# Second graph convolution of a graph network: gathers that accumulate in place of a vector addition

## The chip, the cores and the metric

The kernel runs on one core of one Trainium2 chip. The metric is the device time of one execution in microseconds (us), the median of the executions timed. The core's engines are TensorE (PE), VectorE (DVE), ScalarE (ACT), GpSimd (POOL) and SyncE (SP). They run side by side and meet through semaphores, and 16 DMA engines move the data.

## What is computed

`x` has 100,000 rows of 64 numbers; `src` and `dst` are 50,000 edges, ordered by `dst`. Two edge convolutions come first, then a graph network of two graph convolutions. The part that matters here, cut from the reference:

```
def gcn_conv(x, src, dst, deg_inv_sqrt, W, b):
    h = x @ W
    norm = deg_inv_sqrt[src] * deg_inv_sqrt[dst]
    msg = h[src] * norm[:, None]
    out = jax.ops.segment_sum(msg, dst, num_segments=x.shape[0])
    return out + b
...                       # every node also has an edge to itself
h = relu(gcn_conv(x, src, dst, deg_inv_sqrt, W1, b1))
out = relu(gcn_conv(h, src, dst, deg_inv_sqrt, W2, b2))
```

## The kernel before

The edges are cut into NG = 98 groups of 512 (K = 4 times 128 partitions). The program is a row of stages, and between two stages the engines meet at a barrier. The last stage is the second graph convolution (the functions `gcn2` of the engines) with one step for each group, taken from the last group to the first.

In a step the kernel needs, for the source node of every edge, what the first convolution collected there. That is a sum over the source node's incoming edges (a row of the DRAM table `ag`, picked by the index `eidx`) plus the node's own scaled row `hs` (in the DRAM table `hss`, in the order of the edges). A step n works so, with buffer j = n mod 4:

- SP loads three slabs of 128 KB each: `HSL[j]` from `hss` (line 509), `E2L[j]` from `e2` (line 512) and `AL[j]` from `ag` (line 515). Each has four buffers and waits for DVE to be done with its buffer, four steps back. The load of `HSL` waits for DVE's addition.
- POOL gathers rows of `ag` into the tile `AG[j]`, a view of `GF[j]`: four indirect DMAs of 128 rows of 256 bytes, issued by the helper `gather` on line 538. Then, for group n - 4, it scatters finished rows to the output: four indirect DMAs, line 611. The first waits for DVE's addition four steps back, the second for DVE's last instruction on that group.
- DVE (`q_source`, then `q_dst`, `q_scan_`, `q_normal`, `q_final`) waits for both the gather and the load, adds `AG[j]` and `HSL[j]` into `ZA` (line 1217), copies four columns into `ZS` (line 1220), and multiplies `ZA` into `ZS` (line 1222). Line 1279 writes the finished rows of group n - 2 into `XD`, and ends DVE's step n. So what step n of DVE finishes is scattered in step n + 2 of POOL.
- PE turns `ZS`, multiplies by both weight matrices, and ACT moves results out of PSUM.

POOL reaches this stage without a barrier: it waits for the stores of `ag` (semaphores s_aw) and begins to gather, while SP and DVE wait at the barrier. Steps 0 to 3 of POOL hold gathers alone, so that its first scatter stands behind 20 gathers.

Of the kernel before, what the change touches and what calls it, by code (L numbers as in the profile page):

```python
# [10 lines left out]
P = 128  # L11
N, E, C, HID = 100000, 50000, 64, 128
K = 4
# [9 lines left out]
CB = C + 1  # L23
# [18 lines left out]
def build(nc, x, src, dst, W1a, b1a, W1b, b1b, gamma1, beta1, W2a, b2a, W2b, b2b, gamma2, beta2,  # L42
# [27 lines left out]
    with ExitStack() as ctx:  # L70
# [37 lines left out]
        G = [t[:, :].rearrange("p (k h c) -> p k h c", h=2, c=XW) for t in GF]  # L108
        G2 = [t[:, 0:2 * K * C].rearrange("p (k h c) -> p k h c", h=2, c=C) for t in GF]
        E2G = [t[:, 0:K * C].rearrange("p (k c) -> p k c", c=C) for t in GF]  # L110
        AG = E2G
        bn = sb("bn", [P, 8])
        a1, c1, bias2 = sb("a1", [P, 1]), sb("c1", [P, 1]), sb("bias2", [P, 1])
        diag = sb("diag", [C, 2, C])
# [56 lines left out]

        def tiles_gcn2(tile, many):
            return (many(4, "HSL", [P, K, C]), many(4, "E2L", [P, K, C]),
                    many(4, "AL", [P, K, C]), many(2, "ZA", [P, K, C]), many(2, "ZS", [P, K, CB]),
                    many(2, "ZT", [CB, GE]), many(2, "HT", [P, GE]), many(2, "TQ", [C, GE]), many(2, "MQ", [P, GE]),
                    many(2, "DT", [P, K, C]), many(4, "XI", [P, K, C]), many(2, "xcd", [P, K, C]), many(2, "sqd", [P, K, C]),
                    many(2, "lnd", [P, 5, K]), many(2, "HD", [P, K, C]), many(2, "SD", [P, K, C]), many(2, "ZD", [P, K, CB]),
                    many(2, "ZTD", [CB, GE]), many(2, "HTD", [P, GE]), many(2, "OU", [P, K, C]), many(2, "OV", [P, K, C]))

        (HSL, E2L, AL, ZA, ZS, ZT, HT, TQ, MQ, DT, XI, xcd, sqd, lnd, HD, SD, ZD, ZTD, HTD, OU,  # L180
         OV) = phase(tiles_gcn2)

        bank = [ctx.enter_context(nc.psum_tensor(f"bank{b}", [P, GE], F32)) for b in range(8)]
# [80 lines left out]
            "q_dst_turned", "q_dst_copied", "q_dst_hidden", "q_dst_relu", "q_dst_gt", "q_dst_gt_copied", "q_rows", "q_scattered")  # L264

        def q_src_at(n, part):
            return 2 * n + {"sum": 1, "z": 2}[part]

        def q_row_at(n, part):
            return 6 * n + {"scaled": 1, "added": 2, "x1": 3, "sum": 4, "mean": 5, "xc": 6}[part]  # L270
# [7 lines left out]
        def need(eng, s, value):  # L278
            if not (isinstance(value, int) and value <= 0):
                eng.wait_ge(s, value)  # L280
# [31 lines left out]
        def rev(n):  # L312
            return NG - 1 - n
# [8 lines left out]
        def cell(t, g, *more):  # L322
            return t[(slice(None), bass.ds(g, 1)) + more].rearrange("p a k -> p (a k)")
# [10 lines left out]
        def _(sp):  # L334
# [168 lines left out]
            def gcn2():  # L503
                def step(n, j, rounds):
                    if outside(n):
                        return
                    need(sp, q_src, q_src_at(n - 4, "sum"))
                    held(sp)
                    sp.dma_start(HSL[j][:, :, :].rearrange("p k c -> p (k c)"), slab(hss_g, rev(n))).then_inc(q_hl[j], 16)
                    need(sp, q_row, q_row_at(n - 4, "scaled"))  # L510
                    held(sp)
                    sp.dma_start(E2L[j][:, :, :].rearrange("p k c -> p (k c)"), slab(e2_g, rev(n))).then_inc(q_ld[j], 16)
                    need(sp, q_nrm, q_nrm_at(n - 4, "sum"))
                    held(sp)
                    sp.dma_start(AL[j][:, :, :].rearrange("p k c -> p (k c)"), slab(ag_g, rev(n))).then_inc(q_ld[j], 16)

                run4(sp, step)
                sp.wait_ge(q_sc, 16 * NG * K)
# [17 lines left out]
        def _(pool):  # L536
            def gather(dest, table, index, landed):
                pool.indirect_dma_start(out=dest, out_offset=None, in_=table[:, :],  # L538
                                        in_offset=bass.IndirectOffsetOnAxis(ap=index, axis=0)).then_inc(landed, 16)
# [61 lines left out]
            for n in range(NG + 4):  # L601
                j = n % 4
                if n < NG:
                    need(pool, q_src, q_src_at(n - 4, "sum"))
                    for k in range(K):
                        gather(AG[j][:, k, :], ag, eidx[:, NG - 1 - n, 1, k:k + 1], q_g[j])
                if n >= 4:
                    m = n - 4
                    pool.wait_ge(q_fin, q_fin_at(m, "out"))
                    for k in range(K):  # L610
                        pool.indirect_dma_start(  # L611
                            out=out[:, :], out_offset=bass.IndirectOffsetOnAxis(ap=sidx[:, NG - 1 - m, k:k + 1], axis=0),
                            in_=XD[:, NG - 1 - m, k * C:(k + 1) * C], in_offset=None, bounds_check=N - 1, oob_is_err=False,
                        ).then_inc(q_sc, 16)
# [175 lines left out]
        def _(dve):  # L790
# [104 lines left out]
            def wide(ap, c=C):  # L895
                return ap.unsqueeze(2).to_broadcast([P, ap.shape[1], c])
# [315 lines left out]

            def q_source(n, j, rounds):
                s = j % 2
                dve.wait_ge(q_hl[j], 16 * rounds)
                dve.wait_ge(q_g[j], 64 * rounds)
                dve.tensor_tensor(ZA[s][:, :, :], AG[j][:, :, :], HSL[j][:, :, :], ALU.add).then_inc(q_src, 1)  # L1217
                need(dve, q_T, n - 1)
                held(dve)
                dve.tensor_copy(ZS[s][:, :, C:CB].rearrange("p k a -> p (k a)"), cell(diss, rev(n), slice(None)))  # L1220
                dve.wait_ge(q_src, q_src_at(n, "sum"))
                dve.tensor_tensor(ZS[s][:, :, 0:C], ZA[s][:, :, :], wide(cell(diss2, rev(n), slice(None))), ALU.mult).then_inc(q_src, 1)

            def q_dst(n, j, rounds):
                s = j % 2
# [315 lines left out]
```

## Time and profile before

| | us |
|---|---|
| median of three runs | 3682.73 |
| lowest and highest of them | 3681.87, 3684.89 |
| the profiled execution, its own time | 3676.15 |
| its span, first to last instruction | 3674.3 |
| the last stage in it, from POOL's first gather of `ag` on | 1052.9 |

The profile is one execution. Each instruction stands in it with its start and duration, and idle time is put down to what ended it. "issue" means time in which an engine waited for nothing that the profile shows. The durations on POOL of an indirect DMA are the time in which POOL writes the transfer's descriptors. The transfer itself runs on the DMA engines and lands later.

### The profile page before, as it was taken

The page shows a single profiled execution, that of the slowest core. Times are in us where ns is not written, and L with a number is a line of the kernel's source. Part 1 is how long each engine was busy: PE and PEld are TensorE (multiplying, and loading weights), DVE is VectorE, ACT ScalarE, POOL GpSimd, SP SyncE. Part 2 cuts the span into 40 slices and gives each one's busy share as a digit, 9 for nine tenths or more (in the row PEclk, how much of TensorE's full clock was granted, in tenths as well). Part 3 has the DMA queues.
Part 4 walks back from the last instruction along what each step waited for, and adds up shares of the span by engine and source line. Part 5 has one row for each costly group of instructions (what it writes and reads, how often), then busy time and mean ns, then how long its engine had stood idle before and what let it go on. Part 6 is the DMA issues. An engine that isn't in the chain of part 4 may idle for free.

```text
span 3674.3 us, 53138 instructions
## 1 busy us (share of the span) xinstructions
PE 2439.9 (66%) x9456; PEld 1159.6 (32%) x9456; DVE 2738.9 (75%) x6770; ACT 1360.3 (37%) x2699; POOL 2485.8 (68%) x2459
## 2 busy tenths in 40 slices
PE   6961125566656666646777777777678878778876
PEld 2211112222223333323333333333334444444443
DVE  7995566777767777778887788887677777777775
ACT  0004533333323333334444444444343433333333
POOL 5777777777757777755555555555377777777776
PEclk9985556666666666666555555555676666665666
DMA  1119944444444544434434343444322232222221
GB/s 40 25 25 313 333 132 118 127 125 121 128 107 72 78 77 77 78 75 105 105 102 102 102 101 103 103 102 103 87 64 60 60 62 58 60 60 57 57 57 21
DMA packets 329944, 347.30 MB, mean 95 GB/s; under 512 B 115174, under 2 KB 222488, under 8 KB 329874
## 3 DMA queue, kind: packets, MB, share of 16 engines
q1 hardware_dynamic: 254608, 272.44, 23.2%
q0 software_dynamic: 75264, 74.16, 16.1%
q14 instruction: 56, 0.46, 0.0%
q8 instruction: 14, 0.23, 0.0%
q10 hardware_dynamic: 2, 0.00, 0.0%
HBM read 194.46 MB, written 155.75 MB: 95 GB/s over the span
## 4 chain that ended last, share of the span: by engine, by line
POOL 26%; issue 17%; PE 16%; DVE 8%; ACT 3%; DMA 1%; DVEq 0%; ACTq 0%; POOLq 0%; SPq 0%
POOL GF L538 19%; POOL out L611 7%; PE bank L1457 4%; PE bank L1466 4%; PE bank L1438 3%; PE bank L1451 2%; PE bank L1444 2%; DVE HN L1158 2%; ACT HTN L737 1%; ACT sqs L718 1%; ACT lnn L721 1%; DVE lnn L1155 1%; DMA GF<-ag,eidx 1%; DVE lnn L1170 0%; DVE OB L1165 0%
## 5 line engine op out<-in xcount | busy, mean ns | idle before, releaser
L538 POOL DMA_INDIRECT GF<-e,eidx x784 | 770.7, 983 | 263.4 <-issue 212.7
L611 POOL DMA_INDIRECT out<-XD,sidx x392 | 413.7, 1055 | 130.6 <-issue 116.9
L538 POOL DMA_INDIRECT XD<-in_x,gidx x392 | 389.8, 994 | 151.1 <-issue 126.2
L538 POOL DMA_INDIRECT GF<-xx,gidx x392 | 403.6, 1030 | 119.4 <-issue 119.4
L538 POOL DMA_INDIRECT GF<-ag,eidx x392 | 381.7, 974 | 146.1 <-issue 118.9
L595 POOL TENSOR_TENSOR X<-X,bnrow 128x512 f32<-128x512 f32 x98 | 124.4, 1269 | 369.4 <-DMA X<-in_x 369.3
L1438 PE MATMUL bank<-ident,HN 128*128 128x128 f32 x392 | 107.2, 428 | 184.8 <-DVE HN L1158 184.8
L1324 PE MATMUL bank<-ident,HP 128*128 128x128 f32 x196 | 54.6, 434 | 243.8 <-DVE HP L905 243.8
L1308 PE MATMUL bank<-ohc,ohp 128*128 128x392 bf16 x784 | 196.5, 337 | 28.0 <-DVE ohc L847 22.2
L1505 PE MATMUL bank<-ident,ZD 128*65 128x128 f32 x392 | 103.9, 416 | 150.0 <-DVE ZD L1267 150.0
L1466 PE MATMUL bank<-HTN,gw 128*64 128x512 f32 x392 | 152.3, 867 | 74.4 <-ACT HTN L737 74.4
L1457 PE MATMUL bank<-ZTN,gw 64*128 64x512 f32 x392 | 201.5, 1126 | 0.0
L1515 PE MATMUL bank<-HTD,gw 128*64 128x512 f32 x196 | 188.7, 1065 | 0.0
L1513 PE MATMUL bank<-HT,gw 128*64 128x512 f32 x196 | 188.7, 1065 | 0.0
L847 DVE TENSOR_SCALAR ohc<-iota_h,hpc 128x784 bf16<-128x784 f16 x392 | 174.8, 446 | 0.2 <-issue 0.2
L737 ACT ACTIVATE HTN<-bank,cols 128x512 f32<-128x512 f32 x196 | 124.1, 684 | 137.4 <-PE bank L1457 137.4
L1499 PEld LDWEIGHTS bank<-both,MQ 128*128 128x128 f32 x784 | 150.4, 268 | 77.5 <-issue 74.2
L1385 PE MATMUL bank<-A,Wb 128*128 128x512 f32 x196 | 162.1, 922 | 1.4 <-ACT A L662 1.3
L1343 PE MATMUL bank<-ident,FL 128*64 128x128 bf16 x1568 | 108.6, 278 | 63.7 <-DVE acc L1024 59.2
L1217 DVE TENSOR_TENSOR ZA<-GF,HSL 128x256 f32<-128x256 f32 x98 | 41.6, 425 | 145.8 <-DMA GF<-ag,eidx 141.5
L1493 PE MATMUL bank<-ZT,gw1a 65*128 65x512 f32 x196 | 149.6, 856 | 0.9 <-ACT ZT L763 0.9
L1332 PEld LDWEIGHTS bank<-ident,flags 128*128 (+1 forms) x784 | 61.8, 121 | 276.5 <-issue 276.0
(240 smaller groups left out, 6422.1 us busy)
## 6 DMA issues: line engine op xcount, KB each, us to landing
xx<-xxt SPq DMA_DIRECT2D x98, 272.0 KB, 4.3
e<-MT SPq DMA_DIRECT2D x196, 128.0 KB
xt<-in_x SPq DMA_DIRECT2D x97, 256.0 KB, 4.6
X<-in_x SPq DMA_DIRECT2D x97, 256.0 KB, 3.8
out<-OB SPq DMA_DIRECT2D x97, 256.0 KB, 3.1
hdp<-HDT SPq DMA_DIRECT2D x49, 256.0 KB, 3.6
xs<-GF SPq DMA_DIRECT2D x98, 128.0 KB
m1p<-M SPq DMA_DIRECT2D x49, 256.0 KB, 2.4
```

The costliest lines, as they stand in the source:

```text
L538: pool.indirect_dma_start(out=dest, out_offset=None, in_=table[:, :], in_offset=bass.IndirectOffsetOnAxis(ap=index, axis=0)).then_inc(land ...
L611: pool.indirect_dma_start(out=out[:, :], out_offset=bass.IndirectOffsetOnAxis(ap=sidx[:, NG - 1 - m, k:k + 1], axis=0), in_=XD[:, NG - 1 - ...
L737: act.activation(HTN[:, half, :], pH[half][:, :], ACT.Relu, bias=cols[:, GB1:GB1 + 1]).then_inc(s_hr, 1)
L847: dve.tensor_scalar(ohc[i][:, :], iota_h[:, :], hpc[:, 1, bass.ds(t, 1)], None, ALU.is_equal).then_inc(s_oh, 1)
L1308: last = pe.matmul(bank[half][:, 0:HB], ohp[i][:, :], ohc[i][:, half * HB:(half + 1) * HB], start=first and i == 0, stop=final and i == 3)
L1385: pe.matmul(pU2[:, :], Wb[ph][:, :], A1[:, :], start=True, stop=True).then_inc(c_u2, 1)
L1438: last = pe.transpose(pZT[:, r * P:(r + 1) * P], HN[t][:, 2 * r:2 * r + 2, :].rearrange("p r c -> p (r c)"), ident[:, :])
L1457: pe.matmul(pH[half][:, :], gw1[half * C:(half + 1) * C, :], ZTN[t][half * C:(half + 1) * C, :], start=True, stop=True).then_inc(s_hm, 1)
L1466: last = pe.matmul(pG[half * C:(half + 1) * C, :], gw2[:, :], HTN[:, half, :], start=True, stop=True)
L1499: last = pe.matmul(pO[:, k * C:(k + 1) * C], MQ[u][:, k * P:(k + 1) * P], both[:, :], start=True, stop=True)
L1513: pe.matmul(pGT[0:C, :], gw2[:, :], HT[s][:, :], start=True, stop=True).then_inc(q_gt, 1)
L1515: pe.matmul(pGT[C:P, :], gw2[:, :], HTD[t][:, :], start=True, stop=True).then_inc(q_gd, 1)
```

## The change

The tile `ZA` and the view `AG` go. POOL's gathers of `ag` now name `HSL[j]` as their destination, with an addition as their operation, so the DMA engines add the gathered row onto what SP has loaded there. So each gather must come after the load: POOL waits for the load's semaphore instead of DVE's addition. DVE no longer adds; it waits for the gathers alone and multiplies `HSL[j]` into `ZS`. The semaphore q_src counts one step each group instead of two, and SP's load of `HSL` waits for that multiplication.

```diff
@@ tiles of the stage
-                    many(4, "AL", [P, K, C]), many(2, "ZA", [P, K, C]), many(2, "ZS", [P, K, CB]),
+                    many(4, "AL", [P, K, C]), many(2, "ZS", [P, K, CB]),
@@
         def q_src_at(n, part):
-            return 2 * n + {"sum": 1, "z": 2}[part]
+            return n + {"z": 1}[part]
@@ SP
-                    need(sp, q_src, q_src_at(n - 4, "sum"))
+                    need(sp, q_src, q_src_at(n - 4, "z"))
                     held(sp)
                     sp.dma_start(HSL[j][:, :, :].rearrange("p k c -> p (k c)"), slab(hss_g, rev(n))).then_inc(q_hl[j], 16)
@@ POOL
                 if n < NG:
-                    need(pool, q_src, q_src_at(n - 4, "sum"))
+                    pool.wait_ge(q_hl[j], 16 * (n // 4 + 1))
                     for k in range(K):
-                        gather(AG[j][:, k, :], ag, eidx[:, NG - 1 - n, 1, k:k + 1], q_g[j])
+                        pool.indirect_dma_start(out=HSL[j][:, k, :], out_offset=None, in_=ag[:, :],
+                                                in_offset=bass.IndirectOffsetOnAxis(ap=eidx[:, NG - 1 - n, 1, k:k + 1], axis=0),
+                                                compute_op=ALU.add).then_inc(q_g[j], 16)
@@ DVE
             def q_source(n, j, rounds):
                 s = j % 2
-                dve.wait_ge(q_hl[j], 16 * rounds)
                 dve.wait_ge(q_g[j], 64 * rounds)
-                dve.tensor_tensor(ZA[s][:, :, :], AG[j][:, :, :], HSL[j][:, :, :], ALU.add).then_inc(q_src, 1)
                 need(dve, q_T, n - 1)
                 held(dve)
                 dve.tensor_copy(ZS[s][:, :, C:CB].rearrange("p k a -> p (k a)"), cell(diss, rev(n), slice(None)))
-                dve.wait_ge(q_src, q_src_at(n, "sum"))
-                dve.tensor_tensor(ZS[s][:, :, 0:C], ZA[s][:, :, :], wide(cell(diss2, rev(n), slice(None))), ALU.mult).then_inc(q_src, 1)
+                dve.tensor_tensor(ZS[s][:, :, 0:C], HSL[j][:, :, :], wide(cell(diss2, rev(n), slice(None))), ALU.mult).then_inc(q_src, 1)
```

The order of instructions on POOL where the last stage begins, before. The names in brackets are the semaphores that a row waits for: agg_stored are the stores of `ag`, q_src_step is DVE's count in `q_source`, q_final_step its count in `q_final`.

```order
L538 DMA GF<-ag,eidx 128x64 [waits agg_stored1,agg_stored0]
L538 DMA GF<-ag,eidx 128x64 x15
L538 DMA GF<-ag,eidx 128x64 [waits q_src_step]
L538 DMA GF<-ag,eidx 128x64 x3
L611 DMA out<-XD,sidx 100000x64 [waits q_final_step]
L611 DMA out<-XD,sidx 100000x64 x3
L538 DMA GF<-ag,eidx 128x64 [waits q_src_step]
```

The same place on POOL in the changed kernel. hs_loaded0 to hs_loaded3 are the loads of the four `HSL` buffers.

```order
L605 DMA HSL<-ag,eidx 128x64 [waits hs_loaded0,agg_stored1,agg_stored0]
L605 DMA HSL<-ag,eidx 128x64 x3
L605 DMA HSL<-ag,eidx 128x64 [waits hs_loaded1]
L605 DMA HSL<-ag,eidx 128x64 x3
L605 DMA HSL<-ag,eidx 128x64 [waits hs_loaded2]
L605 DMA HSL<-ag,eidx 128x64 x3
L605 DMA HSL<-ag,eidx 128x64 [waits hs_loaded3]
L605 DMA HSL<-ag,eidx 128x64 x3
L605 DMA HSL<-ag,eidx 128x64 [waits hs_loaded0]
L605 DMA HSL<-ag,eidx 128x64 x3
L612 DMA out<-XD,sidx 100000x64 [waits q_final_step]
```

The number and the places of the gathers are the same. The first sixteen were behind the stores of `ag` alone, and now each group of four is behind its load as well.

The start of DVE's first step in the stage, before:

```order
L1210 TENSOR_TENSOR diss<-diss 128x392 [waits dst_dis,phase_ended]
L1217 TENSOR_TENSOR ZA<-GF,HSL 128x256 [waits agg_gathered0,hs_loaded0,q_dis2]
L1220 COPY ZS<-diss 128x4
L1222 TENSOR_TENSOR ZS<-ZA,diss 128x4x64 [waits q_src_step]
L1227 TENSOR_TENSOR DT<-E2L,bnrow 128x256 [waits dst_rows_loaded0]
```

And in the changed kernel:

```order
L1211 TENSOR_TENSOR diss<-diss 128x392 [waits dst_dis,phase_ended]
L1219 COPY ZS<-diss 128x4 [waits q_dis2,agg_gathered0]
L1220 TENSOR_TENSOR ZS<-HSL,diss 128x4x64
L1225 TENSOR_TENSOR DT<-E2L,bnrow 128x256 [waits dst_rows_loaded0]
L1227 TENSOR_TENSOR DT<-DT,XD 128x256 [waits q_row_step]
```

One instruction of each step is gone, and with it a wait of DVE for itself. The rest of the step keeps its order.

## Rows read from the trace of the kernel before

**Rows 1.** The page: busy time, share of span and instructions by engine.

```profile
PE 2439.9 (66%) x9456; PEld 1159.6 (32%) x9456; DVE 2738.9 (75%) x6770; ACT 1360.3 (37%) x2699; POOL 2485.8 (68%) x2459
```

**Rows 2.** The chain that ended last, shares by line, from 2700 us on.

```profile
by line: POOL GF L538 32.6%; issue 32.3%; POOL out L611 26.2%; DMA GF<-ag,eidx 2.1%; DVE MQ L1246 0.5%; POOLq L611 0.5%; PE bank L1499 0.4%; DVE OV L1276 0.3%; DVE DT L1229 0.3%; DVE HD L1260 0.3%; DVE XD L1279 0.3%; DVE XI L1231 0.3%; DVE 
```

**Rows 3.** Groups by line, last stage: busy us, mean ns, idle before, its releasers.

```profile
L611 POOL DMA_INDIRECT out<-XD,sidx x392 | 413.7, 1055 | 130.6 <-issue 116.9 <-DVE XD L1279 13.7
L538 POOL DMA_INDIRECT GF<-ag,eidx x392 | 381.7, 974 | 146.1 <-issue 118.9 <-DMA ag<-MTG 26.9 <-DVE XD L1279 0.3
...
L1217 DVE TENSOR_TENSOR ZA<-GF,HSL 128x256 f32<-128x256 f32 x98 | 41.6, 425 | 145.8 <-DMA GF<-ag,eidx 141.5 <-DMA HSL<-hss 4.3
```

**Rows 4.** Timeline of POOL, two steps: start, duration, instruction, idle time before.

```profile
3119.16 0.94 POOL L538 DMA_INDIRECT GF<-ag,eidx  x1 [0.30 <-issue]
...
3141.35 1.02 POOL L611 DMA_INDIRECT out<-XD,sidx  x1 [0.31 <-issue]
```

**Rows 5.** Timeline of DVE in the same steps.

```profile
3121.95 0.42 DVE L1217 TENSOR_TENSOR ZA<-GF,HSL 128x256 f32<-128x256 f32 x1 [1.29 <-DMA GF<-ag,eidx]
3122.57 0.42 DVE L1222 TENSOR_TENSOR ZS<-ZA,diss 128x256 f32<-128x256 f32 x1
...
3130.30 0.42 DVE L1279 SCALAR_TENSOR_TENSOR XD<-OV,XI 128x256 f32 x1 [0.25 <-DVE OV L1276]
```

**Rows 6.** Instructions of lines 538 and 611: duration ns min/median/max, first and last start.

```profile
L538 POOL DMA_INDIRECT GF<-ag,eidx x392: 940/954/1237, 2621.4 to 3637.5; - x196
...
L611 POOL DMA_INDIRECT out<-XD,sidx x392: 982/1022/1276, 2656.0 to 3665.6; - x196
```

**Rows 7.** Timeline of POOL and DVE two steps earlier, beside DVE's addition.

```profile
3100.60 1.00 POOL L611 DMA_INDIRECT out<-XD,sidx  x1 [0.30 <-issue]
3101.04 0.43 DVE L1217 TENSOR_TENSOR ZA<-GF,HSL 128x256 f32<-128x256 f32 x1 [1.65 <-DMA GF<-ag,eidx]
```

**Rows 8.** DMA queues, 2700 to 3600 us: packets, MB, share of 16 engines.

```profile
q0 software_dynamic: 21824, 19.55, 15.4%
q1 hardware_dynamic: 36864, 33.57, 13.1%
```

**Rows 9.** Timeline of the stage's start, POOL, DVE and SP.

```profile
2621.37 0.96 POOL L538 DMA_INDIRECT GF<-ag,eidx  x1 [26.89 <-DMA ag<-MTG]
...
2625.14 0.94 POOL L538 DMA_INDIRECT GF<-ag,eidx  x1 [0.30 <-issue]
...
2626.12 0.34 SPq L509 DMA_DIRECT2D HSL<-hss  x1
...
2630.86 0.43 DVE L1217 TENSOR_TENSOR ZA<-GF,HSL 128x256 f32<-128x256 f32 x1 [4.29 <-DMA HSL<-hss]
2631.20 0.16 DVE L1220 COPY ZS<-diss 128x4 f32<-128x4 f32 x1
2631.32 0.42 DVE L1222 TENSOR_TENSOR ZS<-ZA,diss 128x256 f32<-128x256 f32 x1
...
2637.28 0.42 DVE L1217 TENSOR_TENSOR ZA<-GF,HSL 128x256 f32<-128x256 f32 x1
...
2646.02 0.42 DVE L1217 TENSOR_TENSOR ZA<-GF,HSL 128x256 f32<-128x256 f32 x1
...
2655.97 1.17 POOL L611 DMA_INDIRECT out<-XD,sidx  x1 [9.47 <-DVE XD L1279]
```

**Rows 10.** Tile HSL, whole run: DMA to landing, us min/median/max.

```profile
DMA to landing us min/median/max: 1.9/2.0/4.7
```

**Rows 11.** Timeline of the end, POOL and DVE.

```profile
3637.50 0.94 POOL L538 DMA_INDIRECT GF<-ag,eidx  x1 [0.30 <-issue]
...
3640.51 0.42 DVE L1217 TENSOR_TENSOR ZA<-GF,HSL 128x256 f32<-128x256 f32 x1 [1.48 <-DMA GF<-ag,eidx]
...
3656.55 0.98 POOL L611 DMA_INDIRECT out<-XD,sidx  x1 [2.09 <-DVE XD L1279]
...
3665.55 0.98 POOL L611 DMA_INDIRECT out<-XD,sidx  x1 [0.30 <-issue]
```

More of the change, by code:

```diff
@@ L110, in build @@
         E2G = [t[:, 0:K * C].rearrange("p (k c) -> p k c", c=C) for t in GF]
-        AG = E2G
         bn = sb("bn", [P, 8])
@@ L178, in tiles_gcn2 @@
                     many(2, "ZTD", [CB, GE]), many(2, "HTD", [P, GE]), many(2, "OU", [P, K, C]), many(2, "OV", [P, K, C]))
-        (HSL, E2L, AL, ZA, ZS, ZT, HT, TQ, MQ, DT, XI, xcd, sqd, lnd, HD, SD, ZD, ZTD, HTD, OU,
+        (HSL, E2L, AL, ZS, ZT, HT, TQ, MQ, DT, XI, xcd, sqd, lnd, HD, SD, ZD, ZTD, HTD, OU,
          OV) = phase(tiles_gcn2)
```

## The prediction

> **What bounds the kernel now.** The page's busy shares come first, and they mislead: VectorE is the busiest engine with 75% [rows 1], so an edit that takes an instruction off it looks like a gain. Read the stage instead. The chain that ended last, in the last stage, is POOL: 32.6% gathers, 26.2% scatters, and 32.3% "issue", which in the rows of POOL is a fixed 0.30 us ahead of every indirect DMA [rows 2, 4]. The groups of the stage give the step as a sum: four gathers of 974 ns, four scatters of 1055 ns and eight gaps of 0.30 us (118.9 + 116.9 us over 392 + 392) are 10.5 us [rows 3]. The timeline gives the same: from the first scatter at 2655.97 to the last gather at 3637.50 lie 93 steps, 981.5 / 93 = 10.55 us [rows 9, 11]. So POOL has no slack in these 93 steps. It writes descriptors without a break.
>
> DVE has slack. Before its addition it stood idle for 141.5 us in the 98 steps, 1.4 us each, until the gather landed [rows 3]. When nothing keeps it waiting, at the stage's start, a step of DVE takes 8.7 to 9.0 us (2637.28 to 2646.02, and to the next) against POOL's 10.55 [rows 9]. How late may DVE be? The gather that starts at 3119.16 is the last of step n; DVE's step n begins at 3121.95 and writes its rows of n - 2 until 3130.72. POOL scatters these in step n + 2, at 3141.35. The slack is 10.6 us [rows 4, 5].
>
> **What the change removes.** 98 additions of 425 ns, 41.6 us [rows 3], and a wait of DVE for itself: from the start of the addition to that of the multiplication it is 0.62 us in the middle of the stage and 0.46 at its start [rows 5, 9]. In the 93 steady steps all of it lies inside DVE's wait. DVE begins when the gather lands, and then waits 0.6 us longer for the next. It is worth nothing there. What hides it is POOL's step of 10.55 us; were POOL below 9 us, it would be worth up to 98 x 0.62 = 61 us. It counts only where DVE leads: in the first two steps and at the end.
>
> **What it moves: the start.** POOL enters the stage at 2621.37 and gathers at once, since it only waits for the stores of ag. The load of HSL leaves SP at 2626.12, after the barrier, and DVE finds it landed at 2630.86, 4.7 us later; the gathers had landed before [rows 9]. Now the first gather must wait for that load, so I put it at 2630.9, 9.5 us late. This hardly costs 9.5 us, because POOL idles 9.47 us before its first scatter. But DVE now waits for a load and a gather in a row. Four gathers take 3.8 us to the start of the last (2621.37 to 2625.14) [rows 9], and that one lands 2.8 to 3.0 us after its start by the steady rows (3119.16 to 3121.95, 3637.50 to 3640.51) [rows 4, 5, 11]. DVE's copy into ZS then stands at 2630.9 + 3.8 + 2.9 = 2637.6 instead of 2631.20 [rows 9], 6.4 us late. Steps 1 and 2 each give back 0.46. POOL's first scatter follows at 2656.0 + 6.4 - 0.9, 5.5 us late. The 20 gathers ahead of it take 25 us from 2630.9, to 2656, and are no later than that. From there on POOL sets the pace, so the 5.5 us stay to the end. Its bounds: 4.0, if the load lands sooner because no gathers share the DMA engines with it, and 7.0, if the first gathers land slowly among the loads of the first four steps. SP's other loads, E2L and AL, keep their order behind that of HSL and are no later: they wait for nothing new.
>
> **The wait that is added** to every gather, the load of its buffer, costs nothing in the steady steps. SP issues the load for step n + 4 when DVE has finished with the buffer in step n, now 0.6 us later than before, and it lands in 2.0 us at the median, 4.7 at most [rows 10]. POOL wants it four steps later, some 30 us on. Behind a waiting gather on POOL would stand the scatters; they have nothing to fear here.
>
> **The end.** Last gather at 3637.50, DVE from 3640.51, last scatter 3665.55. POOL waits for DVE there (2.09 us before 3656.55) [rows 11], so DVE's chain is the path and 0.46 us come off. A longer landing of an adding gather would be added here once.
>
> **The price of the gather itself** is the large unknown, since no row shows an indirect DMA that adds. It is paid 372 times on the path (the first 20 of 392 lie in POOL's idle time before the first scatter). Lower bound: nothing, the plain gather's 940 ns of minimum with one more flag; no reason speaks for less, as POOL writes the same 128 rows. Upper bound: adding means that each row is read twice and written once, where a plain gather reads once and writes once. If POOL's 974 ns are two equal halves, the third costs 487 ns, 372 x 0.487 = 181 us [rows 3]. Between them stands the only other form of indirect DMA in the trace, the scatter: also 128 rows of 256 bytes, but with a bound to hold each index against. It takes 982 ns at least against 940 [rows 6]: extra handling of 128 rows costs 42 ns. I take this value, 372 x 0.042 = 15.6 us, as it is a measured price of one more thing for POOL to do per row and of the same instruction. The ends stay in the range.
>
> The Trainium skill bears on the upper end. Its page "Collectives: The Full Stack", section "The bandwidth ceiling: the fold count and why AG ≠ RS ≠ AR", says that a reducing transfer hands the DMA engines two read descriptors per chunk where a copy hands them one. No run here shows that yet for a gather; by it the sum would lie between the 21 us below and the 186 of the first rival.
>
> **The sum.** 5.5 at the start, -0.5 at the end, 15.6 for the gathers: 20.6 us. The profiled execution would go from 3676.15 to 3696.8. The median of the runs is 6.6 us above the profiled execution, so the forecast for it is 3682.7 + 20.6 = 3703.3 us. About 0.2%, 7.4 us, is what a measurement of this kernel can tell from no change.
>
> **Rivals.**
> (a) POOL pays for a third descriptor in full. For it: a step has 4 gathers on the bound engine and no slack takes it in. Against it: the scatter's extra work costs only 42 ns. Half of the price, 0.24 us, gives 91 + 5 = 96 us (3779); all of it 181 + 5 = 186 us (3869).
> (b) The gather costs POOL nothing more. Then only start and end remain, 5.0 us: 3687.7, no measurable change. It also stands for the case that the plain gather's 974 ns go on unchanged.
> (c) The faster side: POOL's instructions get shorter. Gathers are 34 ns and scatters 73 ns above their minimum on average [rows 3, 6], in all 392 x 0.107 = 42 us, and this excess may come from DVE working beside them. Shared over some 17 long DVE instructions of a step the addition has 2.5 us of it; if it owned one scatter's excess in each step it would be 98 x 0.073 = 7.2 us. Against it: the scatter beside the addition took 1.00 us, 0.02 over the minimum [rows 7]. The kernel is faster by over 0.2% only if this gives more than 12.4 us and the gather costs nothing: place, the four scatters of a step; price 0.13 us per step. With 15 us it would be 3682.7 + 5 - 15 = 3672.7. The Trainium skill speaks for (c): "SBUF — State Buffer", section "Who interferes with whom", has a VectorE instruction with two SBUF inputs contend with a GpSimd instruction that reads SBUF, and the addition is one. The row of the scatter beside it shows almost nothing of that; if the rule ruled here the sum would be lower by the 2.5 to 7.2 us above.
> (d) The adding DMAs are slow on the DMA engines. The queue of POOL takes 15.4% of the 16 engines and SP's 13.1% [rows 8]; even three times 15.4% leaves room. It decides only if a gather lands more than 10.6 + 1.6 us later than now, 15 us after its start. Then each step is longer than 10.55; with 1 us more per step 3682.7 + 5 + 93 = 3781.
>
> **How the numbers follow.** The forecast, a surcharge between about 10 and 100 ns per gather: 0.38. Rival (a): 0.20. Rival (b): 0.27. Rival (c): 0.08. Rival (d): 0.07. The forecast's own range goes from 3690 to 3725. The range over the cases starts at 3678, where (b) and the milder part of (c) lie, and goes to 3800, which takes in the lower half of (a) and (d). What is left out is the full price of (a) and the lower end of (c), less than 0.2 together. Slower by over 0.2%: forecast, (a) and (d), 0.65. Within 0.2%: (b), 0.27. Faster: (c), 0.08.
>
> **What would show it.** In the profile of the changed kernel: the gathers' minimum, now on line 605, 982 if the forecast holds, 940 for (b), 1180 or more for (a); the first gather at 2630.9 instead of 2621.37 and the first scatter near 2661.5; DVE's wait for the gather still 2 us or more per step, ended by the DMA; POOL's gaps still 0.30 and its steps 10.55 plus four times the surcharge. The forecast is wrong in kind if POOL waits in the steady steps, for a load or for DVE, and wrong in size if the minimum of the gather lies outside 950 to 1040 ns.

## The result, and the profile after

| | before | changed |
|---|---|---|
| median, us | 3682.30 | 3908.87 |
| lowest and highest, us | 3681.59, 3684.89 | 3906.84, 3913.77 |
| profiled execution, us (span) | 3676.15 (3674.3) | 3909.88 (3907.9) |

The changed kernel is slower by 226.6 us. The ratio is 1.0613, 95% interval 1.0600 to 1.0626. The forecast was 3703.3 us, and the range ended at 3800. So the sign was right, and the size was wrong by far.

The page's busy shares after the change, against [rows 1]:

```profile
PE 2553.1 (65%) x9456; PEld 1222.4 (31%) x9456; DVE 2692.8 (69%) x6672; ACT 1364.3 (35%) x2699; POOL 2715.1 (69%) x2459
```

DVE has 98 instructions and 46 us less. POOL has the same 2459 instructions and 229 us more. TensorE takes 113 us more for the same matmuls; its mean granted clock over the span is 0.609 instead of 0.636. This is off the path: once its gathers have begun, POOL stands still for little more than gaps of 0.30 us in the rows below. The groups of the last stage say which instructions POOL's 229 us are (line, engine, operation, count, busy us, mean ns, idle time before):

```profile
L605 POOL DMA_INDIRECT HSL<-ag,eidx x392 | 617.4, 1575 | 154.7 <-issue 100.6 <-DMA HSL<-hss 35.6 <-DVE XD L1277 18.6
L612 POOL DMA_INDIRECT out<-XD,sidx x392 | 406.7, 1037 | 120.1 <-issue 119.2 <-DVE XD L1277 0.8
...
L1219 DVE COPY ZS<-diss 128x4 f32 (+1 forms) x98 | 18.5, 189 | 428.1 <-DMA HSL<-ag,eidx 427.9 <-issue 0.2
```

Against [rows 3]: an adding gather holds POOL for 1575 ns where a plain one took 974, 601 ns more. The scatters are as before, 18 ns shorter. DVE's wait for the gather is 427.9 us instead of 141.5: the engine that lost an instruction now waits three times as long. The 18.6 us that stand behind "DVE XD L1277" are 61 gaps of 0.30 us, the length of any other gap on POOL. It names the engine that signalled about then and is no wait for it.

The two forms' spread (duration ns min/median/max, first and last start), against [rows 6]:

```profile
L605 POOL DMA_INDIRECT HSL<-ag,eidx x392: 1537/1560/1851, 2637.4 to 3872.4; - x196
```

The shortest adding gather, 1537 ns, is longer than the longest plain one of this stage, 1237. So the instruction itself is longer, whatever runs beside it. The price is the same at each place in a step. Between 2690 and 3600 us the first to the fourth gather of a step take 1.64, 1.57, 1.54 and 1.54 us on average, and in the kernel before 1.03, 0.97, 0.94 and 0.94. The timeline of POOL in the middle of the stage, against [rows 4]:

```profile
3202.82 1.54 POOL L605 DMA_INDIRECT HSL<-ag,eidx  x1 [0.30 <-issue]
3204.66 1.03 POOL L612 DMA_INDIRECT out<-XD,sidx  x1 [0.30 <-issue]
...
3208.86 0.98 POOL L612 DMA_INDIRECT out<-XD,sidx  x1 [0.30 <-issue]
3210.15 1.61 POOL L605 DMA_INDIRECT HSL<-ag,eidx  x1 [0.30 <-issue]
```

And DVE beside it, against [rows 5]:

```profile
3202.49 0.42 DVE L1277 SCALAR_TENSOR_TENSOR XD<-OV,XI 128x256 f32 x1 [0.25 <-DVE OV L1274]
3206.84 0.18 DVE L1219 COPY ZS<-diss 128x4 f32 x1 [3.92 <-DMA HSL<-ag,eidx]
```

POOL still works without a pause, with gaps of 0.30 us. DVE ends a step at 3202.91 and stands still for 3.92 us.

**Where the 233.6 us of span went.** Three stretches of the profiled executions add up to them. The start (POOL's first scatter) and the end, against [rows 9, 11]:

```profile
2632.84 0.35 SPq L508 DMA_DIRECT2D HSL<-hss  x1
...
2637.43 1.60 POOL L605 DMA_INDIRECT HSL<-ag,eidx  x1 [35.56 <-DMA HSL<-hss]
...
2673.20 1.55 POOL L605 DMA_INDIRECT HSL<-ag,eidx  x1 [0.30 <-issue]
2675.06 1.05 POOL L612 DMA_INDIRECT out<-XD,sidx  x1 [0.30 <-issue]
...
3872.44 1.54 POOL L605 DMA_INDIRECT HSL<-ag,eidx  x1 [0.30 <-issue]
```

- From the first scatter to the last gather, 93 steps: 3872.44 - 2675.06 = 1197.4 us against 981.5, so 215.9 us, or 2.32 per step. That is 4 x 0.601 less 4 x 0.018.
- Up to the first scatter: 2675.06 against 2655.97, 19.1 us. Of these, 6.7 lie ahead of the stage (SP's load of HSL goes out at 2632.84 against 2626.12). They have nothing to do with the edit. The stage before it took longer in this execution; the other kernels below, which do not differ there, reach their first gather anywhere between 2619 and 2643 us. The other 12.4 are the load (landed after 4.6 us) and 20 adding gathers, 37.6 us.
- After the last gather: 3907.9 - 3872.4 = 35.5 against 36.8, so -1.3 us.

The DMA queue of POOL gives one more fact about an adding gather, from 2700 to 3600 us (packets, MB, share of 16 engines), against [rows 8]:

```profile
q0 software_dynamic: 49057, 16.58, 14.7%
...
out<-XD,sidx POOLq DMA_INDIRECT x280
HSL<-ag,eidx POOLq DMA_INDIRECT x279, 3.7
```

Before, 682 transfers made 21824 packets, 32 each. If the 280 scatters still make 32 each, the 279 adding gathers make (49057 - 8960) / 279 = 144 each. The stage's start bears it out: from 2637 to 2676.5 us, with 20 adding gathers and next to nothing of the scatters, this queue moved 2879 packets, and 20 x 144 are 2880. 144 = 128 + 16: as many packets as rows and 16 more, where a plain gather makes 32 in all. The queue's share is no larger than before, 14.7% against 15.4%, and a gather lands 3.7 us after its start instead of 3.1, as much later as POOL is done later.

### The profile page after: what moved, and what is told of

It is laid out like the page before. It is cut to its first block, busy times and chain, and to the rows that moved or that the text cites. A ratio compares the mean times of both kernels' runs of the same rounds, so it can differ in the third digit from the quotient of the medians.

```text
span 3907.9 us, 52827 instructions
## 1 busy us (share of the span) xinstructions
PE 2553.1 (65%) x9456; PEld 1222.4 (31%) x9456; DVE 2692.8 (69%) x6672; ACT 1364.3 (35%) x2699; POOL 2715.1 (69%) x2459
## 3 DMA queue, kind: packets, MB, share of 16 engines
q0 software_dynamic: 119168, 74.16, 15.6%
## 4 chain that ended last, share of the span: by engine, by line
POOL 24%; PE 15%; issue 15%; DVE 10%; DMA 4%; ACT 3%; DVEq 1%; ACTq 0%; POOLq 0%; SPq 0%
POOL GF L537 9%; POOL HSL L605 9%; POOL out L612 6%; PE bank L1455 4%; PE bank L1464 4%; DMA HSL<-ag,eidx 3%; PE bank L1436 3%; PE bank L1449 2%; PE bank L1442 2%; DVE HN L1159 2%; ACT HTN L738 2%; ACT sqs L719 1%; ACT lnn L722 1%; DVE lnn L1156 1%; DVE MQ L1244 1%
## 5 line engine op out<-in xcount | busy, mean ns | idle before, releaser
L605 POOL DMA_INDIRECT HSL<-ag,eidx x392 | 617.4, 1575 | 154.7 <-issue 100.6
L1219 DVE COPY ZS<-diss 128x4 f32 (+1 forms) x98 | 18.5, 189 | 428.1 <-DMA HSL<-ag,eidx 427.9
L1482 PE MATMUL bank<-ident,ZS 128*65 128x128 f32 x392 | 100.0, 403 | 292.1 <-DVE ZS L1220 292.1
L1497 PEld LDWEIGHTS bank<-both,MQ 128*128 128x128 f32 x784 | 186.4, 326 | 100.5 <-issue 97.9
L1491 PE MATMUL bank<-ZT,gw1a 65*128 65x512 f32 x196 | 184.3, 1043 | 1.0 <-ACT ZT L764 1.0
L1487 PE MATMUL bank<-ZTD,gw1a 65*128 65x512 f32 x196 | 179.4, 1016 | 0.0
L764 ACT ACTIVATE ZT<-bank 65x512 f32<-65x512 f32 x98 | 58.2, 593 | 331.8 <-PE bank L1482 331.7
L1497 PE MATMUL bank<-both,MQ 128*128 128x64 f32 x784 | 173.1, 400 | 0.9 <-ACT MQ L786 0.9
```

Of the source, the lines that this page charges most:

```text
L605: pool.indirect_dma_start(out=HSL[j][:, k, :], out_offset=None, in_=ag[:, :], in_offset=bass.IndirectOffsetOnAxis(ap=eidx[:, NG - 1 - n, 1 ...
L1491: pe.matmul(pHS[:, :], gw1a[:, :], ZT[s][:, :], start=True, stop=True).then_inc(q_hm, 1)
L1497: last = pe.matmul(pO[:, k * C:(k + 1) * C], MQ[u][:, k * P:(k + 1) * P], both[:, :], start=True, stop=True)
```

## The experiments

The theory, P: POOL pays for each adding gather while it writes the descriptors, and nothing else in the change matters. Rivals: W, the new waits (each gather behind its load) are the cause; S, the load and the gather disturb each other at the tile. Where an experiment leaves work out, its expectation says so. The kernel before ran beside all of them: its medians were 3680.15, 3681.09 and 3678.47 us in the three groups of runs.

### The new waits without the addition in the DMA

```diff
-                                                in_offset=bass.IndirectOffsetOnAxis(ap=eidx[:, NG - 1 - n, 1, k:k + 1], axis=0),
-                                                compute_op=ALU.add).then_inc(q_g[j], 16)
+                                                in_offset=bass.IndirectOffsetOnAxis(ap=eidx[:, NG - 1 - n, 1, k:k + 1], axis=0)).then_inc(q_g[j], 16)
```

> The changed kernel with its new waits, order and buffers, but with plain gathers into HSL in place of adding ones; the node's own row is thereby left out of the sum. Theory P (POOL pays for every adding gather while it writes its descriptors, 601 ns each): the gathers fall back to a minimum of about 940 ns, steps to 10.55 us, and only the late start stays: first gather some 10 to 16 us later than before, 5 to 12 us in all, 3688 to 3694 us. Theory W (POOL now waits for the load of HSL, or DVE starts too late, because each gather stands behind its load): the time stays near 3900 us. Theory S (SP's load and POOL's gather into the same tile disturb each other on the way to the tile): the gathers stay above 1.2 us.

Measured: 3681.79 us against 3680.15, ratio 1.0004, interval 0.9994 to 1.0013. All of the loss goes with this one argument. W and S fall: every wait, every load and every tile of the changed kernel is there. Its rows (instruction, min/median/max; then the timeline of the start):

```profile
L605 POOL DMA_INDIRECT HSL<-ag,eidx x392: 940/950/1227, 2634.6 to 3643.6; - x196
```

```profile
2630.20 0.35 SPq L508 DMA_DIRECT2D HSL<-hss  x1
...
2634.64 0.97 POOL L605 DMA_INDIRECT HSL<-ag,eidx  x1 [35.58 <-DMA HSL<-hss]
...
2642.20 0.17 DVE L1218 COPY ZS<-diss 128x4 f32<-128x4 f32 x1 [11.53 <-DMA HSL<-ag,eidx]
...
2667.16 1.24 POOL L611 DMA_INDIRECT out<-XD,sidx  x1 [7.64 <-DVE XD L1276]
```

It also isolates the small terms of the forecast. SP's first load of HSL goes out at 2630.20 here, so the first scatter comes 37.0 us after it; before it came 29.9 us after (2655.97 - 2626.12) [rows 9]. The late start costs 7.1 us, where the forecast had 5.5 with an upper bound of 7.0. The timeline of DVE says why. Its first copy into ZS stands at 2642.20, 12.0 us after the load was issued; before, this was 5.1 us (2631.20 - 2626.12), so it is 6.9 late, near the 6.4 of the forecast. But the two times 0.46 us that DVE's shorter steps were to give back by the first scatter did not come. The 93 steps take 3643.6 - 2667.2 = 976.4 us, 5.1 fewer than before. So two small terms nearly cancel, and the total came out lower than the 3688 to 3694 us that were expected.

### The addition in the DMA without the new waits

```diff
-                        gather(AG[j][:, k, :], ag, eidx[:, NG - 1 - n, 1, k:k + 1], q_g[j])
+                        pool.indirect_dma_start(out=AG[j][:, k, :], out_offset=None, in_=ag[:, :],
+                                                in_offset=bass.IndirectOffsetOnAxis(ap=eidx[:, NG - 1 - n, 1, k:k + 1], axis=0),
+                                                compute_op=ALU.add).then_inc(q_g[j], 16)
```

> The kernel before, waits, loads, VectorE's addition and all, but its gathers of ag are made to add onto the tile AG, so old sums stay in it; nothing else is moved. Theory P: each gather takes 1.56 us at the median, a step 12.9 us, and the time is 3682 + 93 x 2.33 + 2.6 (20 gathers of 1.86 us before the first scatter end at 2658.6 instead of the 2656.0 of before), about 3901 us. Theory W and theory S: 3682 us, no change, as no gather waits for a load and no load writes the tile.

Measured: 3904.83 us, ratio 1.0616, interval 1.0599 to 1.0634; expected 3901. The gathers are as in the changed kernel:

```profile
L606 POOL DMA_INDIRECT GF<-ag,eidx x392: 1537/1563/1856, 2623.1 to 3863.7; - x196
```

VectorE still does all its work here, and yet the kernel takes about the time of the changed one. With the experiment before, this puts the loss on the adding gathers alone.

### One adding gather in four

```diff
-                    for k in range(K):
+                    for k in range(1):
+                        pool.indirect_dma_start(out=AG[j][:, k, :], out_offset=None, in_=ag[:, :],
+                                                in_offset=bass.IndirectOffsetOnAxis(ap=eidx[:, NG - 1 - n, 1, k:k + 1], axis=0),
+                                                compute_op=ALU.add).then_inc(q_g[j], 16)
+                    for k in range(1, K):
                         gather(AG[j][:, k, :], ag, eidx[:, NG - 1 - n, 1, k:k + 1], q_g[j])
```

> As the run before it, but only the first of a step's four gathers adds (its quarter of the tile keeps old sums). Theory P with a price for each adding gather: 3682 + 93 x 0.60 = 3738 us, the other three gathers unchanged at 0.95 us. If the price were paid once per step for switching between adding and plain transfers: nearly as much as with four, about 3850 to 3900 us.

Measured: 3748.99 us, 68.8 above the kernel before it (ratio 1.0189, interval 1.0172 to 1.0206). Four adding gathers cost 224.7 above the same kernel before; a quarter of that is 56. So the price is paid by each adding gather and not once per step. It is 12.6 us more than a quarter. The rows say where (groups, as above):

```profile
L538 POOL DMA_INDIRECT GF<-ag,eidx x294 | 297.9, 1013 | 89.6 <-issue 89.6
L606 POOL DMA_INDIRECT GF<-ag,eidx x98 | 162.3, 1656 | 56.5 <-issue 29.3 <-DMA ag<-MTG 26.9 <-DVE ZS L1226 0.3
```

The adding gather takes 1656 ns, 81 more than the mean in the changed kernel. Most of this is its place: the first gather behind the scatters took 1.64 us there too. The plain ones after it take 1013 ns, 39 more than in [rows 3]. So each step pays 0.08 + 3 x 0.04 = 0.2 us more than a quarter, 18 us in 93 steps. The scatters, 1036 ns against 1055, give back 4 x 0.019 x 93 = 7 us of it, and some 11 to 12 are left. Behind an adding gather, a plain one is longer than at the same place of a step before, by 0.03 to 0.12 us on average; why was not tried.

### VectorE's addition alone left out

```diff
...
-                dve.tensor_tensor(ZA[s][:, :, :], AG[j][:, :, :], HSL[j][:, :, :], ALU.add).then_inc(q_src, 1)
...
-                dve.tensor_tensor(ZS[s][:, :, 0:C], ZA[s][:, :, :], wide(cell(diss2, rev(n), slice(None))), ALU.mult).then_inc(q_src, 1)
+                dve.tensor_tensor(ZS[s][:, :, 0:C], AG[j][:, :, :], wide(cell(diss2, rev(n), slice(None))), ALU.mult).then_inc(q_src, 1)
```

As in the changed kernel, q_src counts one step each group, and the waits for it follow.

> The kernel before without VectorE's addition: the gathered rows alone are multiplied, the node's own row is left out, and SP still loads it. It measures what the removed instruction is worth by itself. Theory P: nothing in the steady steps, 0.5 us at the start and at the end each, 3681 us, within 0.2% of before. If the addition took POOL's time by working beside its scatters: 3673 us or less, scatters of 0.98 to 1.02 us.

Measured: 3676.58 us against 3680.15, ratio 0.9991, interval 0.9982 to 1.0001. So 41.6 us of VectorE's time are worth at most 0.2% and perhaps nothing. The gathers' mean is 965 ns instead of 974, the scatters' 1049 instead of 1055. Over 372 of each that would be 372 x 0.015 = 5.6 us, the size of the 5.1 us that the 93 steps of the first experiment gained as well. The profiles of these two kernels point the same way. The timed difference alone does not prove it.

### Rows and bytes of an adding gather

Four kernels change the form of the gathers in the kernel before. Each ran once, so only the lengths of their instructions are read, and not their times. The first has four forms in each step, each on a line of its own:

```diff
-                        gather(AG[j][:, k, :], ag, eidx[:, NG - 1 - n, 1, k:k + 1], q_g[j])
+                    pool.indirect_dma_start(out=AG[j][0:128, 0, 0:64], out_offset=None, in_=ag[:, :], in_offset=bass.IndirectOffsetOnAxis(ap=eidx[0:128, NG - 1 - n, 1, 0:0+1], axis=0), compute_op=ALU.add).then_inc(q_g[j], 16)
+                    pool.indirect_dma_start(out=AG[j][0:64, 1, 0:64], out_offset=None, in_=ag[:, :], in_offset=bass.IndirectOffsetOnAxis(ap=eidx[0:64, NG - 1 - n, 1, 1:1+1], axis=0), compute_op=ALU.add).then_inc(q_g[j], 16)
+                    pool.indirect_dma_start(out=AG[j][0:64, 2, 0:64], out_offset=None, in_=ag[:, :], in_offset=bass.IndirectOffsetOnAxis(ap=eidx[0:64, NG - 1 - n, 1, 2:2+1], axis=0)).then_inc(q_g[j], 16)
+                    pool.indirect_dma_start(out=AG[j][0:128, 3, 0:64], out_offset=None, in_=ag[:, :], in_offset=bass.IndirectOffsetOnAxis(ap=eidx[0:128, NG - 1 - n, 1, 3:3+1], axis=0)).then_inc(q_g[j], 16)
```

> The kernel before with four forms of gather in each step, on lines of their own: adding on 128 rows, adding on 64 rows, plain on 64 rows, plain on 128 rows (half the rows of two gathers are left out, and old sums stay in the tile). Price by the row (each row that adds costs POOL 601 / 128 = 4.7 ns): adding on 64 rows is 0.30 us above plain on 64 rows. Price by the instruction (another path through POOL's program, taken once): adding on 64 rows is 0.60 us above plain on 64 rows. The plain pair tells what of 0.94 us goes by rows.

Measured (min/median/max):

```profile
L605 POOL DMA_INDIRECT GF<-ag,eidx x98: 1560/1625/1855, 2627.9 to 3755.1; - x98
...
L606 POOL DMA_INDIRECT GF<-ag,eidx x98: 1429/1429/1687, 2629.8 to 3757.0; - x98
...
L607 POOL DMA_INDIRECT GF<-ag,eidx x98: 936/1072/1179, 2631.5 to 3758.7; - x98
...
L608 POOL DMA_INDIRECT GF<-ag,eidx x98: 972/1111/1222, 2632.8 to 3760.0; - x98
```

By minima, adding on 64 rows is 0.49 us above plain on 64. That is neither the 0.30 of a price by the row nor the 0.60 of one by the instruction, but a part of each. The two stand at different places in the step; against the 1408 ns of the kernel with adding gathers of 64 rows alone, below, the difference is 0.47. A plain gather of 64 rows takes nearly as long as one of 128: 936 ns at the minimum against 940 in the kernel before. Fewer plain rows were not run.

The second varies the bytes of a row, and the rows further. The gather of k = 1 is that of k = 0 without the addition, and that of k = 3 is that of k = 2 on 32 rows:

```diff
+                    pool.indirect_dma_start(out=AG[j][0:128, 0, 0:32], out_offset=None, in_=ag[:, :].rearrange("n (a c) -> (n a) c", c=32), in_offset=bass.IndirectOffsetOnAxis(ap=eidx[0:128, NG - 1 - n, 1, 0:0+1], axis=0), compute_op=ALU.add).then_inc(q_g[j], 16)
...
+                    pool.indirect_dma_start(out=AG[j][0:96, 2, 0:64], out_offset=None, in_=ag[:, :], in_offset=bass.IndirectOffsetOnAxis(ap=eidx[0:96, NG - 1 - n, 1, 2:2+1], axis=0), compute_op=ALU.add).then_inc(q_g[j], 16)
...
```

> The kernel before with four other forms in each step: adding on 128 rows of 128 bytes, plain on 128 rows of 128 bytes, adding on 96 rows and adding on 32 rows of 256 bytes (what they gather is not the reference's). Theory P, price by the row and not by the byte: adding on 128 short rows takes 1.54 us as on full ones, plain 0.94; adding on 96 rows 1.54 less a quarter of what goes by rows. If POOL waited for the DMA engines to make room, bytes would count: 128 short rows would take clearly less than 1.54 us.

Measured: adding on 128 rows of half the bytes 1550 ns at the minimum, against 1560 on full rows at the same place in the step. So the bytes of a row count for 10 ns at most. Nor does the price come from waiting for earlier transfers to drain: the first adding gather of the changed kernel took 1.60 us after 35.56 us in which POOL issued nothing, and the first gather of a later step takes 1.64. 96 rows took 1425 ns at the minimum, 32 rows 1337.

The other two have one form alone, so that no change of form blurs the minimum. One is shown, the other has 16 for 64:

```diff
-                        gather(AG[j][:, k, :], ag, eidx[:, NG - 1 - n, 1, k:k + 1], q_g[j])
+                        pool.indirect_dma_start(out=AG[j][0:64, k, :], out_offset=None, in_=ag[:, :],
+                                                in_offset=bass.IndirectOffsetOnAxis(ap=eidx[0:64, NG - 1 - n, 1, k:k + 1], axis=0),
+                                                compute_op=ALU.add).then_inc(q_g[j], 16)
```

> As add_only, all four gathers adding, but on 64 rows each (half of the rows are left out, old sums stay). From mixed_rows (1.43 us on 64 rows beside 0.94 plain): minimum 1.41 to 1.43 us against 1.54 on 128; a price wholly by rows would give 1.24, one wholly by instruction 1.54.

> As the run before it on 16 rows each. From mixed_columns (1.34 us on 32 rows): about 1.32 us if a fixed part of some 0.4 us is paid by every adding gather; 1.02 us if the price went by rows.

Measured, 64 rows and then 16 rows:

```profile
L606 POOL DMA_INDIRECT GF<-ag,eidx x392: 1408/1439/1672, 2622.7 to 3801.7; - x196
```

```profile
L606 POOL DMA_INDIRECT GF<-ag,eidx x392: 1302/1372/1585, 2643.2 to 3810.5; - x196
```

With 1537 ns on 128 rows the three minima give (1537 - 1408) / 64 = 2.0 ns a row and (1408 - 1302) / 48 = 2.2 ns a row. Carried on to no rows, this would be 1302 - 16 x 2.1 = 1.27 us. If a plain gather stays at 0.94 us, an adding one pays an estimated 0.33 us whatever its rows, and 0.27 us more on 128 of them. The line is no more than an average. At 96 rows it gives 1.47 us and the shortest one took 1.425, hardly more than 64 rows (1.408). So the steps between are uneven, and how the time goes by rows stays open. What is shown without a line is that a gather of 16 rows, an eighth of them, still pays 0.36 us of the 0.60. The expectation for 16 rows, 1.32, was met.

The queue again shows a packet for each row: 79.8 packets a gather on 64 rows (64 + 16) and 32 on 16 rows (16 + 16), reckoned as above. The Trainium skill, "Collectives: The Full Stack", section "The bandwidth ceiling: the fold count and why AG ≠ RS ≠ AR", has a reducing transfer take two read descriptors per chunk where a copy takes one. The part of the price that grows with the rows would fit more to write for each row, but no run here shows the descriptors themselves. The 0.36 us that 16 rows still pay do not follow from a price by the row, and what POOL does in that time was not tried.

### One adding transfer a step in place of four

This version computes the right sum: plain gathers into HSL, and a step later one direct DMA from POOL that adds the slab of hss.

```diff
...
+                        gather(HSL[j][:, k, :], ag, eidx[:, NG - 1 - n, 1, k:k + 1], q_g[j])
...
+                if 1 <= n <= NG:
+                    m, i = n - 1, (n - 1) % 4
+                    pool.wait_ge(q_g[i], 64 * (m // 4 + 1))
+                    pool.dma_start(HSL[i][:, :, :].rearrange("p k c -> p (k c)"), slab(hss_g, NG - 1 - m),
+                                   accum_op=ALU.add).then_inc(q_hl[i], 16)
-                if n >= 4:
-                    m = n - 4
+                if n >= 5:
+                    m = n - 5
```

Beside this, SP no longer loads HSL, POOL waits for the stores of hss as well before the stage, and DVE waits for the adding transfer instead of the gathers.

> A version that gives the right sum with one adding transfer per step instead of four: POOL gathers plainly into HSL, and one step later issues a direct DMA that adds the slab of hss (128 rows of 1 KB) onto it; SP no longer loads it, POOL scatters one step later (five steps back). Theory P: a step of 10.55 us plus one more POOL instruction with its gap. If a direct adding DMA costs like a plain gather plus a price by rows (0.94 + 0.60 + 0.30): 12.4 us a step, 3682 + 98 x 1.85 = 3863 us. If its contiguous rows are cheap to describe (0.6 us with the gap): 3741 us. In no case faster than before.

Measured: 3772.25 us, ratio 1.0243, interval 1.0226 to 1.0260. It is better than the changed kernel and worse than the kernel before. The timeline of POOL:

```profile
3218.29 0.94 POOL L534 DMA_INDIRECT HSL<-ag,eidx  x1 [0.30 <-issue]
3219.24 1.01 POOL L607 DMA_DIRECT2D HSL<-hss  x1
3220.56 1.06 POOL L613 DMA_INDIRECT out<-XD,sidx  x1 [0.30 <-issue]
```

The adding transfer (L607) takes 1.01 us and comes without a gap ahead of it. The result lies between the two guesses. The same kernel with a direct DMA that copies instead:

```diff
-                    pool.dma_start(HSL[i][:, :, :].rearrange("p k c -> p (k c)"), slab(hss_g, NG - 1 - m),
-                                   accum_op=ALU.add).then_inc(q_hl[i], 16)
+                    pool.dma_start(HSL[i][:, :, :].rearrange("p k c -> p (k c)"), slab(hss_g, NG - 1 - m)).then_inc(q_hl[i], 16)
```

> As direct_add, but the direct DMA of POOL copies the slab of hss over the gathered rows instead of adding it (the sum of the neighbours is left out). Direct adding took 1.01 us of POOL. If adding makes POOL's work on a direct transfer longer by a fixed part, as on a gather (about 0.4 us), the plain copy takes 0.5 to 0.6 us and the time falls to some 3730 us. If the extra belongs to indirect transfers only, it takes 1.0 us as well, 3772 us.

Measured: 3721.70 us, ratio 1.0121, interval 1.0105 to 1.0136, and

```profile
L607 POOL DMA_DIRECT2D HSL<-hss x98: 590/605/617, 2628.9 to 3679.6; - x98
```

605 ns at the median against 1013: adding costs 0.41 us on a direct transfer of 128 rows too, 98 x 0.41 = 40 us, most of what lies between the two kernels (50.6 us by their medians, 1.2% or 45 us by their ratios). So an addition has a price without any indirection too, about two thirds of the 0.60 us that a gather pays. Packets follow here as well: reckoned as above, the adding transfer makes 142 and the plain one 48.

### A kernel that beats both

If POOL's instructions are the path of the whole stage, then the 9.47 us in which POOL waits for its first scatter [rows 9] are the one large pause to win. Two more groups of gathers fit there.

```diff
-            for n in range(NG + 4):
+            for n in range(NG + 6):
...
-                if n >= 4:
-                    m = n - 4
+                if n >= 6:
+                    m = n - 6
```

> The kernel before, result and all, with one change: POOL's scatters lag six steps behind its gathers instead of four, so that it gathers on in the 9.47 us in which it waited for its first scatter. Theory P (POOL's descriptor writing is the path of the whole stage): POOL works without a pause, 784 x (1.015 + 0.30) = 1031 us from its first gather, and the stage ends up to 12 us sooner: 3668 to 3672 us. If VectorE's chain were the path instead, it would not move: 3680 us.

Measured: 3667.81 us against 3678.47 in the same group of runs, ratio 0.9969, interval 0.9957 to 0.9981. It is faster than the kernel before by 10.7 us, 0.3%, and than the changed one by 241. The wait is gone:

```profile
2659.58 1.14 POOL L538 DMA_INDIRECT GF<-ag,eidx  x1 [0.30 <-issue]
2661.03 0.94 POOL L538 DMA_INDIRECT GF<-ag,eidx  x1 [0.30 <-DVE ZS L1222]
```

VectorE does the same work as before. In the profiles the stage takes 1038.5 us from POOL's first gather to the end of the span, against 1052.9: POOL's pauses in it are 11.2 us shorter and its instructions 3.3. The two spans are nearly equal (3673.8 and 3674.3 us) only because POOL reached this stage 14 us later in this execution, the slowest of the six. So POOL's idle time came off the total nearly one to one, which is also the strongest evidence on who sets the pace.

## Why the prediction was right or wrong

**Right: what bounds the stage.** POOL without slack, DVE with 1.4 us a step. Leaving the addition out alone moved the time by 0.1% (interval -0.2 to 0.0), and filling POOL's one large pause moved it by 10.7 us where up to 12 were expected (interval 7 to 16).

**Right: that the new wait costs nothing in the steady steps,** and that SP's loads keep up. With the waits and plain gathers the kernel takes what it took before.

**Nearly right with plain gathers, wrong with adding ones: start and end.** 7.1 us were measured for the late start with plain gathers (forecast 5.5, bounds 4.0 and 7.0), as the 0.9 us that two shorter steps of DVE were to give back did not come. With adding gathers one step of the reasoning broke: "the first 20 of 392 lie in POOL's idle time" holds up to about 0.3 us of surcharge, and at 0.6 they take 37.6 us and set the first scatter themselves, 12.4 us late. The end gained 1.3 us instead of 0.5.

**Wrong: "The price of the gather itself".** This is the term that failed: 42 ns were taken, 601 were measured, 223.6 us instead of 15.6 over the same 372. The place was right, POOL's time for each gather on the path, and the size was wrong fourteenfold. Two errors are in that step. The first is the choice: the nearest row was a scatter with a bounds test, and it was taken as the price of "one more thing to do per row". It was the nearest row only in kind of instruction. It does nothing that reads the destination, so it said nothing on adding. The second is the upper bound of 487 ns. It divided 974 ns into a reading and a writing half, as if POOL's time went by what it writes for each row. The plain gather takes the same for 64 rows and for 128 (936 and 940 ns), so half of its time is no price for writing rows. And more than half of what adding costs is still paid on 16 rows, 0.36 of 0.60 us, which no division of the old price bounds. That POOL's program takes another way for an adding transfer would fit this; it was argued and not shown. No row of the trace before could exclude this, so the range should have stayed open above, and rival (a) deserved more than 0.20.

**The rivals.** (a), POOL pays for the third descriptor in full, named the right engine and place; its 3869 us are 40 short. Its working, a third descriptor for each row, was not borne out: more than half of the price is there on 16 rows already. (b), nothing more: excluded. (c), POOL's instructions get shorter without the addition: 5 to 6 us in the two profiles, inside the 2.5 to 7.2 of the forecast and far below the 12.4 that it needed. The Trainium skill, "SBUF — State Buffer", section "Who interferes with whom", has a VectorE instruction with two SBUF inputs contend with GpSimd's reads of SBUF, but infers in the same place that writing descriptors needs the other interface, which the prediction left out. The rows show 15 ns a pair of gather and scatter; the timed runs cannot tell it from nothing. (d), slow adding on the DMA engines: not so, the queue's share is 14.7% and a gather lands 0.6 us later, which is POOL's own 0.6.

## What to carry to other kernels

Ask which engine the work moves to, and not only which engine it leaves: 0.42 us came off an engine that was waiting, and 4 x 0.60 us went onto the one that everything waits for. An accumulating DMA from GpSimd is not a plain DMA with a flag; where GpSimd's instructions are the path, measure how long one holds GpSimd before it replaces an addition on a VectorE that waits. And where an engine is the bound of a stage, look for its first long pause: here a lag of six steps instead of four won 10.7 us, while leaving out VectorE's addition altogether won 3.6, which the interval does not set apart from nothing.

## What the hardware showed that was not expected

- An indirect DMA that adds takes POOL 1302, 1408 and 1537 ns at the minimum for 16, 64 and 128 rows, while a plain gather takes 0.94 us for 64 and for 128 rows. Half the bytes in each row make it 10 ns shorter (1550 against 1560 ns).
- A direct DMA of 128 rows of 1 KB takes POOL 605 ns plain and 1013 ns adding, and it follows without the 0.30 us gap that stands ahead of every indirect one.
- An adding gather makes 144 packets on 128 rows, 80 on 64 and 32 on 16, which is one per row and 16 more; a plain one of 128 rows makes 32 in all.
- The first gather behind the scatters is longer than the third and fourth of its step, plain (1.03 against 0.94 us on average) and adding (1.64 against 1.54). Plain gathers that follow an adding one are slower by some 40 ns than in the kernel before.
